# Part C of a two-layer attention kernel: the residual's matmuls become transposes, padding is filled on another engine, weights are loaded at another step

## The chip, the core and the metric

The kernel runs on one core of one Trainium2 chip. The metric is the device time of one execution in microseconds (us), from the first to the last instruction with what lies around them. The engines are TensorE (PE, with its weight loads listed apart as PEld), VectorE (DVE), ScalarE (ACT), GpSimd (POOL) and SyncE (SP), which here only issues DMAs. Each runs its own instructions in order and waits on semaphores for the others.

## What is computed

Four images of 56 x 56 positions with 256 channels go through two pre-normalised layers. `_gn` is a group norm over 32 groups. Part C of the kernel holds the projection `@ w_proj` of layer 0, its residual addition, and all of layer 1.

```
# layer 0
n = _gn(x); q, k, v = split(n @ w_qkv)            # 8 heads of 32
x = x + softmax((q*s) @ (k*s).T) @ v @ w_proj      # s = 32 ** -0.25
# layer 1, within each row of 56 positions
n = _gn(x); f = n @ Wf + bf; g = n @ Wg + bg; h = n @ Wh + bh
x = x + sigmoid(f @ g.T) @ h
```

## The kernel before

Three parts run one after the other. Part A normalises x and makes q, k and v; part B is the attention of layer 0, and most of the time; part C is the rest. The change touches part C alone, `part_c`.

Part C cuts each image into 7 chunks of 448 positions (8 rows of 56), so there are N = 28 chunks. Every engine walks through steps s = 0 to 38. At step s chunk s is projected, and chunk n = s - 9 (`BEHIND` = 9) is in layer 1, because the group norm of an image needs all seven of its chunks. Products of full precision are made of three one-pass products of a high and a low part (`three_passes`, lines 240 to 242), and so ACT casts a high part, and POOL (for `att`) or DVE (for `yn` and the weights) subtracts to get the low one.

What PE does at a step, in this order: `f_g(n)` (f and g), `scores(n-1)`, `weighted_h(n-2)` (the sigmoid weights times h, line 1336), at two steps of each image a tiny product for the group norm (`average_means`, `average_spread`, lines 198 and 217), `project(s)`, `h_rows(n)` and `residual(n-1)`. The result of a chunk lies in two banks, `bank_o[e]`. `residual` puts y into them, transposed: per chunk 2 banks x 2 x 2 = 8 plain fp32 matmuls with y as the stationary operand and the 128 x 128 identity as the moving one (line 1293). Only the first of a bank has `start`. At the next step but one `weighted_h` adds to what is there, and ACT copies the sum out to `z`, from which SP stores it (four DMAs).

Who feeds `project(s)`: SP loads `att` (3 buffers, AR) and `xT` (4 buffers) three steps ahead; load s+3 waits until POOL has split chunk s. ACT casts `att_high` once `att` has landed, POOL subtracts to `att_low` (line 1431), and PE starts. DVE then adds x to get y (line 1464) and takes its statistics (line 1469).

The start of part C, which the change touches: POOL first fills the padding columns of `y`, `yn_high`, `yn_low` and `fg` with zeros (lines 1436 and 1437). PE waits for that (`padded`) and for the first part of the weights before its first product. The weights and biases of layer 1 come in seven DMAs (`load_rest`, lines 1239 to 1245), issued at SP's step 3. ACT casts these weights at its step 5 (line 1414), after it has waited for all seven, and ahead of `split_att(6)`; DVE makes their low part at its step 6, ahead of the mean of the first image. PE needs them at step 9. The profile does not name the buffers, so the casts of chunks 0, 1, 2 and on are told apart by their order.

Of the kernel before, what the change touches and what calls it, by code (L numbers as in the profile page):

```python
# [30 lines left out]
F32 = mybir.dt.float32  # L31
# [10 lines left out]
SIDE = 56  # L42
# [4 lines left out]
CW = 448  # L47
# [84 lines left out]
START = 1  # L132
# [1000 lines left out]
def part_c(nc, k, B, d, w_proj, Wf, bf, Wg, bg, Wh, bh, out):  # L1133
# [6 lines left out]
    ROW, ROWS, QUADS = 64, 8, 2  # L1140
    with ExitStack() as ctx:
# [5 lines left out]
        def sem(name, by="SP"):  # L1147
            sems[by].append(ctx.enter_context(nc.semaphore("c_" + name)))
            return sems[by][-1]
# [29 lines left out]
        att_split_high, att_split = sem("att_split_high", "ACT"), sem("att_split", "POOL")  # L1179
        yn_split_high, yn_split = sem("yn_split_high", "ACT"), sem("yn_split", "DVE")  # L1180
        p_done, y_done, normed = sem("p_done", "PE"), sem("y_done", "DVE"), sem("normed", "DVE")
        y_added, pads, padded = sem("y_added", "PE"), sem("pads", "POOL"), sem("padded", "POOL")
        fg_done, fg_read, s_done = sem("fg_done", "PE"), sem("fg_read", "ACT"), sem("s_done", "PE")
        sig_done = sem("sig_done", "ACT")
        h_done, h_read = sem("h_done", "PE"), sem("h_read", "DVE")
# [33 lines left out]
        with nc.Block() as block:  # L1219
            @block.sync  # L1220
            def _(sp):
                for s in sems["SP"]:
                    sp.sem_inc(s, START)

                def load_att(n):
                    b, c = divmod(n, NC)
                    sp.wait_ge(att_split, START + prior(n, AR))
                    sp.dma_start(att[:, n % AR], d["att"][b, :, :, cols(c)].rearrange("g p t -> p g t")) \
                        .then_inc(att_loaded[n % AR], 16)

                def load_x(n):
                    b, c = divmod(n, NC)
                    sp.wait_ge(normed, START + CH * prior(n, YR))
                    sp.wait_ge(y_done, START + CH * prior(n, XR))
                    sp.dma_start(xT[:, n % XR], d["xT"][b, :, :, cols(c)].rearrange("h p t -> p h t")) \
                        .then_inc(x_loaded[n % XR], 16)

                def load_rest():
                    sp.dma_start(w_all[:, :, FG:FG + CK], Wf.rearrange("(h p) n -> p h n", p=P)).then_inc(w_loaded, 16)
                    sp.dma_start(w_all[:, :, FG + CK:H_], Wg.rearrange("(h p) n -> p h n", p=P)).then_inc(w_loaded, 16)  # L1240
                    sp.dma_start(w_all[:, :, H_:], Wh.rearrange("(h p) n -> p h n", p=P)).then_inc(w_loaded, 16)  # L1241
                    sp.dma_start(bias_fg[0:CK], bf.rearrange("(p a) -> p a", a=1)).then_inc(w_loaded, 16)
                    sp.dma_start(bias_fg[CK:], bg.rearrange("(p a) -> p a", a=1)).then_inc(w_loaded, 16)
                    for e in range(2):
                        sp.dma_start(bias_h[:, e, :], bh.rearrange("(a n) -> a n", a=1).broadcast_to([P, C])) \
                            .then_inc(w_loaded, 16)

                def store(n):
                    b, c = divmod(n, NC)
                    sp.wait_ge(z_done, START + 2 * (n + 1))  # L1250
                    for e in range(2):
                        for kk in range(2):
                            sp.dma_start(out_rows[b, c, kk, :, e], z[kk * ROW:kk * ROW + SIDE, n % 2, e]) \
                                .then_inc(z_stored[n % 2], 16)

                sp.dma_start(w_all[:, :, 0:C], w_proj.rearrange("(h p) n -> p h n", p=P)).then_inc(wp_loaded, 16)
                for n in range(3):
                    load_att(n)
                    load_x(n)
                for s in range(N + BEHIND + 2):  # L1260
                    if s + 3 < N:
                        load_att(s + 3)
                        load_x(s + 3)
                    if s == 3:
                        load_rest()
                    if s > BEHIND + 1:
                        store(s - BEHIND - 2)
                for i in range(2):
                    sp.wait_ge(z_stored[i], START + 64 * (N // 2))

            @block.tensor
            def _(pe):
# [14 lines left out]
                def residual(n):  # L1287
                    for e in range(2):
                        pe.wait_ge(z_done, START + max(0, 2 * n + e - 1))
                        for q in range(QUADS):  # L1290
                            for ch in range(CH):
                                at_cols = slice(q * C + ch * P, q * C + (ch + 1) * P)
                                last = nc.tensor.matmul(bank_o[e][:, at_cols], pair(y[:, n % YR, ch, e], q),  # L1293
                                                        k["ident"][:], start=q == 0 and ch == 0, stop=False)
                    last.then_inc(y_added, 1)

                def f_g(n):
# [41 lines left out]
                    last.then_inc(o_done, 1)  # L1339

                pe.wait_ge(w_split, START + 2)
                pe.wait_ge(padded, START + 1)
                for s in range(N + BEHIND + 2):
                    n = s - BEHIND
                    b = after_last(s, 2)
                    if b is not None:
                        pe.wait_ge(sig_done, START + max(0, n - 1))
                        gn[b % 2].average_spread(pe, b // 2)
                    if s == BEHIND:
                        pe.wait_ge(w_split, START + 4)  # L1350
                    if 0 <= n < N:
                        f_g(n)
                    if b is not None:
                        pe.wait_ge(gn[b % 2].var_done, START + 2 * (b // 2) + 2)
                    if 0 <= n - 1 < N:
                        scores(n - 1)
                    if 0 <= n - 2 < N:
                        weighted_h(n - 2)
                    b = after_last(s, 1)
                    if b is not None:  # L1360
                        pe.wait_ge(sig_done, START + max(0, n))
                        gn[b % 2].average_means(pe, b // 2)
                    if s < N:
                        project(s)
                    if 0 <= n < N:
                        h_rows(n)
                    if 0 <= n - 1 < N:
                        residual(n - 1)

            @block.scalar  # L1370
            def _(act):
# [36 lines left out]
                for s in range(N + BEHIND + 2):  # L1408
                    n = s - BEHIND
                    if 0 <= n < N:  # L1410
                        evacuate_fg(n)
                    if s == 5:
                        act.wait_ge(w_loaded, START + 16 * 7)
                        nc.scalar.copy(w_high[:, :, FG:], w_all[:, :, FG:]).then_inc(w_split, 1)
                    if 0 <= n + 1 < N:
                        split_yn(n + 1)
                    if 0 <= n - 1 < N:
                        sigmoid(n - 1)
                    if 0 <= n - 2 < N:
                        results(n - 2)  # L1420
                    if s + 1 < N:
                        split_att(s + 1)

            @block.gpsimd
            def _(pool):
                for s in sems["POOL"]:
                    pool.sem_inc(s, START)

                def split_att(n):
                    pool.wait_ge(att_split_high, START + n + 1)  # L1430
                    nc.gpsimd.tensor_tensor(att_low[:, n % AR], att[:, n % AR], att_high[:, n % AR].bitcast(F32),  # L1431
                                            ALU.subtract).then_inc(att_split, 1)

                for t in (y[:].rearrange("p n h e r t -> p n h (e r) t"), yn_high[:], yn_low[:]):
                    rows = t.rearrange("p n h r t -> p (n h r) t")
                    nc.gpsimd.memset(rows[:, :, SIDE:ROW].bitcast(F32), 0.0).then_inc(pads, 1)
                nc.gpsimd.memset(fg[:, :, :, CW:CW + ROW - SIDE], 0.0).then_inc(pads, 1)
                split_att(0)
                pool.wait_ge(pads, START + 4)
                pool.sem_inc(padded, 1)  # L1440
                for s in range(N + BEHIND):
                    b = after_last(s, 2)
                    if b is not None:
                        gn[b % 2].rstd(pool, b // 2)
                    if s + 1 < N:
                        split_att(s + 1)

            @block.vector
            def _(dve):
# [43 lines left out]
                                        ALU.add).then_inc(h_read, 1)  # L1493

                split_w(slice(0, FG), 1)
                for s in range(N + BEHIND + 1):
                    n = s - BEHIND
                    b = after_last(s, 2)
# [11 lines left out]
                        gn[b % 2].spread(dve, b // 2)  # L1510
                    if s < N:
                        add_residual(s)
                    if s == 6:
                        split_w(slice(FG, WN), 3)


# [39 lines left out]
```

## Time and profile before

| | us |
|---|---|
| median of 3 runs | 3101.18 (3100.49 to 3102.91) |
| the profiled execution | 3100.91 |
| its span, first to last instruction | 3099.1 |
| part C in the span | from 2763 to 3099 |
| PE busy | 2995.5 (97%) |

In the rows below times are microseconds from the start of the span unless a column says ns. A row of a timeline gives the start, the length, the engine (SPq is SP's queue of DMAs), the line, the operation, output and inputs, and in brackets how long the engine had been idle and what ended it. Matmuls overlap with the next one, so the distance between two starts is what one costs, not its length. "x16" merges sixteen records; a plain fp32 matmul leaves two records.

### The profile page before, as it was taken

To read this page: it belongs to the slowest core of one execution; us is meant where nothing else is said; L and a number is where in the kernel's file an instruction comes from. 1 tells how busy PE (TensorE), PEld (TensorE's weight loads), DVE (VectorE), ACT (ScalarE), POOL (GpSimd) and SP (SyncE) were. 2 spreads that over 40 slices of the span, in tenths; PEclk is the share of its full clock that TensorE was granted. 3 is DMA by queue.
4 is the path that set the end of the run, shared out by engine and by line. 5 is a ranking of instruction groups with operands and counts; after the bars stand their busy time and mean duration, and the time that the engine had idled before them with its cause. 6 is when DMAs were issued, how large, how long until landed. Compare 5 with 4: busy or idle time off the path is not lost. (4 is left out here: it accounts for less than half of the span.)

```text
span 3099.1 us, 77224 instructions
## 1 busy us (share of the span) xinstructions
PE 2995.5 (97%) x32636; PEld 1415.8 (46%) x32636; DVE 2777.6 (90%) x1999; ACT 2718.4 (88%) x3446; POOL 432.2 (14%) x590
## 2 busy tenths in 40 slices
PE   7998999999999999999999999999999999968999
PEld 6886333333333333333333333333333333327887
DVE  5764999999999999999999999999999999965553
ACT  5555999999999999999999999999999999953443
POOL 2222011111111111111111111111111111123210
PEclk9999999999999999999999999999999999978999
DMA  8878432243323333323432343224322333235422
GB/s 301 308 296 307 127 56 55 58 110 58 59 63 105 53 59 91 78 54 59 102 68 55 53 121 61 47 52 120 59 49 55 53 61 58 42 87 168 132 90 67
DMA packets 144449, 302.08 MB, mean 97 GB/s; under 512 B 19732, under 2 KB 116464, under 8 KB 143088
## 3 DMA queue, kind: packets, MB, share of 16 engines
q1 hardware_dynamic: 119472, 207.72, 19.6%
q0 software_dynamic: 24640, 89.53, 17.9%
q8 instruction: 253, 4.15, 0.6%
q14 instruction: 84, 0.69, 0.1%
HBM read 117.67 MB, written 103.81 MB: 71 GB/s over the span
## 5 line engine op out<-in xcount | busy, mean ns | idle before, releaser
L957 ACT ACTIVATE b_prob<-b_scores 128x448 f32<-128x448 f32 (+1 forms) x2800 | 2379.2, 918 | 19.7 <-PE b_scores L780 16.7
L790 PE MATMUL b_out<-b_prob,b_v_st 128*32 128x448 f32 x11200 | 1342.6, 551 | 0.8 <-ACT b_att L845 0.6
L780 PE MATMUL b_scores<-b_q_st,b_k_st 32*128 32x448 f32 x16800 | 1235.8, 395 | 14.4 <-DMA b_k_st<-k_scratch 11.0
L780 PEld LDWEIGHTS b_scores<-b_q_st,b_k_st 32*128 32x128 f32 x16800 | 694.1, 183 | 1057.5 <-ACT b_prob L957 929.1
L839 DVE TENSOR_TENSOR b_other<-b_other,b_prob 128x1792 f32<-128x1792 f32 x560 | 1130.7, 2019 | 5.9
L839 DVE TENSOR_TENSOR b_total<-b_total,b_prob 128x1792 f32<-128x1792 f32 x560 | 1127.6, 2014 | 0.5 <-ACT b_prob L957 0.5
L790 PEld LDWEIGHTS b_out<-b_prob,b_v_st 128*32 128x32 f32 x11200 | 227.6, 108 | 437.0 <-issue 426.9
L1076 POOL DMA_DIRECT2D b_total<-b_prob x55 | 46.6, 848 | 1223.2 <-ACT b_prob L957 1179.4
L1389 ACT ACTIVATE c_fg<-c_bank,c_bias_fg 32x448 f32<-32x448 f32 x56 | 35.0, 626 | 146.2 <-PE c_bank L242 145.5
L835 DVE TENSOR_TENSOR b_total<-b_prob 128x1792 f32<-128x1792 f32 x56 | 113.1, 2019 | 14.6 <-ACT b_prob L957 14.6
L576 DVE SCALAR_TENSOR_TENSOR a_parts<-a_bank,a_parts 128x448 fp32r<-128x448 f32 x112 | 69.8, 623 | 62.3 <-ACT a_parts L473 62.3
L1100 POOL DMA_DIRECT2D b_inv<-inv_scratch x220 | 109.4, 503 | 116.2 <-DMA inv_scratch<-b_inv_few 108.7
L835 DVE TENSOR_TENSOR b_other<-b_prob 128x1792 f32<-128x1792 f32 x56 | 113.4, 2025 | 6.9 <-ACT b_prob L957 6.7
L1485 DVE TENSOR_TENSOR c_yn_low<-c_yn,c_yn_high 128x896 fp32r<-128x896 f32 x28 | 30.6, 1092 | 90.2 <-ACT c_yn_high L1383 90.2
L1095 POOL DMA_DIRECT2D inv_scratch<-b_inv_few x55 | 31.0, 564 | 482.6 <-DVE b_inv_few L1018 482.6
L240 PE MATMUL a_bank<-a_xn_high,a_w_high 128*128 128x448 f32 x224 | 86.3, 385 | 10.1 <-POOL a_xn_low L516 9.8
L473 ACT ACTIVATE a_parts<-a_bank 128x448 fp32r<-128x448 f32 x112 | 60.9, 544 | 28.4 <-PE a_bank L242 21.8
L241 PE MATMUL a_bank<-a_xn_low,a_w_high 128*128 128x448 f32 x224 | 82.4, 368 | 0.0
L242 PE MATMUL a_bank<-a_xn_high,a_w_low 128*128 128x448 f32 x224 | 82.4, 368 | 0.0
L1431 POOL TENSOR_TENSOR c_att_low<-c_att,c_att_high 128x896 fp32r<-128x896 f32 x28 | 59.2, 2121 | 156.5 <-ACT c_att_high L1378 144.9
L240 PE MATMUL c_bank<-c_att_high,c_w_high 128*128 128x448 f32 x112 | 46.8, 418 | 35.4 <-POOL c_att_low L1431 33.8
L1090 POOL DMA_DIRECT2D b_inv_few<-sums_scratch x55 | 31.3, 569 | 319.0 <-DMA sums_scratch<-b_sums 319.0
(141 smaller groups left out, 2081.5 us busy)
## 6 DMA issues: line engine op xcount, KB each, us to landing
b_total<-b_other POOLq DMA_DIRECT2D x55, 896.0 KB, 7.0
q_scratch<-a_parts SPq DMA_DIRECT2D x56, 448.0 KB, 7.3
k_scratch<-a_parts SPq DMA_DIRECT2D x56, 448.0 KB, 7.3
b_q_st<-q_scratch SPq DMA_DIRECT2D x56, 448.0 KB, 3.5
b_total<-b_prob POOLq DMA_DIRECT2D x55, 448.0 KB, 6.6
a_x_in<-in_x SPq DMA_DIRECT2D x28, 448.0 KB, 7.5
xT_scratch<-a_xT SPq DMA_DIRECT2D x4, 3136.0 KB, 10.3
att_scratch<-b_att SPq DMA_DIRECT2D x56, 224.0 KB, 1.9
```

Source lines behind the costliest of these rows:

```text
L240: nc.tensor.matmul(out, lh, rh, start=first, stop=False)
L241: nc.tensor.matmul(out, lh, rl, start=False, stop=False)
L242: return nc.tensor.matmul(out, ll, rh, start=False, stop=last)
L473: nc.scalar.activation(parts[:, n, 0, :], bank_q[i % 3][:, 0:CW], ACT.Copy, scale=SCALE) \
L576: v.scalar_tensor_tensor(out=parts[:, n, 1, :], in0=bank_q[i % 3][:, 0:CW], scalar=SCALE, in1=parts[:, n, 0, :].bitcast(F32), op0=ALU.mult ...
L780: last = nc.tensor.matmul(scores[:, bank_of(side, h), 0:CW], k_st[g][ks][rows, cols], q_st[rows, slot, qs, :], start=n == 0, stop=n == len ...
L790: last = nc.tensor.matmul(out_ps[h * HD:(h + 1) * HD, 0:CW], v_st[g][:, kt, h * HD:(h + 1) * HD], prob[:, ring, h, :], start=kt == 0, stop ...
L835: nc.vector.tensor_tensor(out, prob[:, ring(kt - 1)], prob[:, ring(kt)], ALU.add).then_inc(added, 1)
L839: nc.vector.tensor_tensor(out, out, prob[:, ring(kt)], ALU.add).then_inc(added, 1)
L957: nc.scalar.activation(prob[0:m, n % RING, to, :], scores[0:m, of, 0:CW], ACT.Exp, bias=-SHIFT) \
L1100: pool.dma_start(inv[h * HD:(h + 1) * HD, :], d["inv"][u, h:h + 1].broadcast_to([HD, CW])) \
L1431: nc.gpsimd.tensor_tensor(att_low[:, n % AR], att[:, n % AR], att_high[:, n % AR].bitcast(F32), ALU.subtract).then_inc(att_split, 1)
```

## The change

`residual` issues the same 8 products per chunk with `is_transpose=True`. The fills of the padding move from POOL to DVE, behind DVE's first split of weights, and PE waits for them at step 9 where it waited ahead of step 0. `load_rest` moves from SP's step 3 to step 0, the cast of those weights on ACT from step 5 to 6, and their subtraction on DVE from step 6 to 7.

```diff
@@ SP
-                    if s == 3:
+                    if s == 0:
                         load_rest()
@@ PE, residual(n)
                                 last = nc.tensor.matmul(bank_o[e][:, at_cols], pair(y[:, n % YR, ch, e], q),
-                                                        k["ident"][:], start=q == 0 and ch == 0, stop=False)
+                                                        k["ident"][:], start=q == 0 and ch == 0, stop=False,
+                                                        is_transpose=True)
@@ PE, before and in the loop over s
                 pe.wait_ge(w_split, START + 2)
-                pe.wait_ge(padded, START + 1)
...
                     if s == BEHIND:
                         pe.wait_ge(w_split, START + 4)
+                        pe.wait_ge(padded, START + 4)
@@ ACT
-                    if s == 5:
+                    if s == 6:
                         act.wait_ge(w_loaded, START + 16 * 7)
@@ POOL
-                for t in (y[:].rearrange("p n h e r t -> p n h (e r) t"), yn_high[:], yn_low[:]):
-                    rows = t.rearrange("p n h r t -> p (n h r) t")
-                    nc.gpsimd.memset(rows[:, :, SIDE:ROW].bitcast(F32), 0.0).then_inc(pads, 1)
-                nc.gpsimd.memset(fg[:, :, :, CW:CW + ROW - SIDE], 0.0).then_inc(pads, 1)
                 split_att(0)
-                pool.wait_ge(pads, START + 4)
-                pool.sem_inc(padded, 1)
@@ DVE
                 split_w(slice(0, FG), 1)
+                for t in (y[:].rearrange("p n h e r t -> p n h (e r) t"), yn_high[:], yn_low[:]):
+                    rows = t.rearrange("p n h r t -> p (n h r) t")
+                    v.memset(rows[:, :, SIDE:ROW].bitcast(F32), 0.0).then_inc(padded, 1)
+                v.memset(fg[:, :, :, CW:CW + ROW - SIDE], 0.0).then_inc(padded, 1)
...
-                    if s == 6:
+                    if s == 7:
                         split_w(slice(FG, WN), 3)
```

On POOL, at the start of part C. Each row is an instruction in program order with what it waits for; `ISA` is an instruction without operands that the program places ahead of the first subtraction.

```order
-L1436 MEMSET c_y 128x192x8
-L1436 MEMSET c_yn_high 128x48x8
-L1436 MEMSET c_yn_low 128x48x8
-L1437 MEMSET c_fg 32x4x8
-L1431 ISA
-L1431 TENSOR_TENSOR c_att_low<-c_att,c_att_high 128x896 [waits c_att_split_high]
```

```order
+L1425 UNCONDITIONAL_BRANCH [waits barrier_Pool_Activation_PE_DVE_SP_gather]
+L1432 ISA
+L1432 TENSOR_TENSOR c_att_low<-c_att,c_att_high 128x896 [waits c_att_split_high] x9
```

The four fills are gone, and `ISA` stands first.

On SP, the loads that come after those of chunks 0, 1 and 2. The first two rows are the loads of chunk 3; rows with a minus stood there before.

```order
 L1228 DMA c_att<-att_scratch 128x2x448 [waits c_att_split]
 L1235 DMA c_xT<-xT_scratch 128x2x448 [waits c_y_done,c_normed]
-L1228 DMA c_att<-att_scratch 128x2x448 [waits c_att_split]
-L1235 DMA c_xT<-xT_scratch 128x2x448 [waits c_y_done,c_normed]
-L1228 DMA c_att<-att_scratch 128x2x448 [waits c_att_split]
-L1235 DMA c_xT<-xT_scratch 128x2x448 [waits c_y_done,c_normed]
-L1228 DMA c_att<-att_scratch 128x2x448 [waits c_att_split]
-L1235 DMA c_xT<-xT_scratch 128x2x448 [waits c_y_done,c_normed]
 L1239 DMA c_w_all<-in_L_conv_Wf 128x2x32
 L1240 DMA c_w_all<-in_L_conv_Wg 128x2x32
```

The loads of chunks 4, 5 and 6 now stand behind the seven of the second layer's weights and biases.

On ACT, around the cast of the second layer's weights: before, behind the cast of chunk 5.

```order
3848 L1378 CAST c_att_high<-c_att 128x896 [waits c_p_done,c_att_loaded2]
3849 L1414 CAST c_w_high<-c_w_all 128x2x320 [waits c_w_loaded]
3850 L1378 CAST c_att_high<-c_att 128x896 [waits c_p_done,c_att_loaded0]
3851 L1378 CAST c_att_high<-c_att 128x896 [waits c_p_done,c_att_loaded1]
```

And now:

```order
3848 L1379 CAST c_att_high<-c_att 128x896 [waits c_p_done,c_att_loaded2]
3849 L1379 CAST c_att_high<-c_att 128x896 [waits c_p_done,c_att_loaded0]
3850 L1415 CAST c_w_high<-c_w_all 128x2x320 [waits c_w_loaded]
3851 L1379 CAST c_att_high<-c_att 128x896 [waits c_p_done,c_att_loaded1]
```

The cast of chunk 6 (`c_att_loaded0`) now stands ahead of the weights', which needs all seven loads.

## Rows read from the trace of the kernel before

**Rows 1.** Page, busy time of each engine

```profile
PE 2995.5 (97%) x32636; PEld 1415.8 (46%) x32636; DVE 2777.6 (90%) x1999; ACT 2718.4 (88%) x3446; POOL 432.2 (14%) x590
```

**Rows 2.** Windows, part C: length, busy PE, PEld, DVE, ACT, POOL, clock, DMA, GB/s

```profile
2763.00:2826.00 63.00, 31.20 (x112) 26.78 (x113) 22.66 (x45) 11.39 (x13) 21.88 (x15) 0.67 0.58 189
2826.00:3013.00 187.00, 184.28 (x1615) 158.65 (x1615) 104.48 (x184) 80.85 (x128) 41.62 (x21) 1.00 0.38 119
3013.00:3099.00 86.00, 79.29 (x811) 66.63 (x809) 31.60 (x54) 33.34 (x58) 0.69 (x1) 0.99 0.22 65
```

**Rows 3.** Timeline of PE, one step from residual to residual

```profile
2903.01 1.95 PE L1293 MATMUL c_bank<-ident,c_y 128*128 128x128 f32 x16
...
2904.99 0.36 PE L241 MATMUL c_bank<-c_yn_low,c_w_high 128*64 128x448 f32 x1
2905.20 0.36 PE L242 MATMUL c_bank<-c_yn_high,c_w_low 128*64 128x448 f32 x1
...
2913.10 1.95 PE L1293 MATMUL c_bank<-ident,c_y 128*128 128x128 f32 x16
```

**Rows 4.** Timeline of PE, eight transposes of part A among other products

```profile
144.15 0.93 PE L358 MATMUL a_bank<-ident,a_x_in 112*128 112x112 f32 x8
...
145.06 0.28 PE L241 MATMUL a_bank<-a_w_low,a_xn_high 128*128 128x256 f32 x1
145.17 0.28 PE L242 MATMUL a_bank<-a_w_high,a_xn_low 128*128 128x256 f32 x1
```

**Rows 5.** Timeline of POOL at the start of part C

```profile
2766.88 1.38 POOL L1436 MEMSET c_y<- 128x1536 f32 x1 [15.27 <-POOLq L865]
...
2768.91 0.11 POOL L1437 MEMSET c_fg<- 32x32 f32 x1
2780.63 6.16 POOL L1431 TENSOR_TENSOR c_att_low<-c_att,c_att_high 128x896 fp32r<-128x896 f32 x3 [11.60 <-issue]
```

**Rows 6.** Timeline of PE: chunks 4, 5, 6 begin; mean; after chunk 7

```profile
2795.15 0.44 PE L240 MATMUL c_bank<-c_att_high,c_w_high 128*128 128x448 f32 x1
...
2797.65 0.42 PE L240 MATMUL c_bank<-c_att_high,c_w_high 128*128 128x448 f32 x1
...
2807.49 0.74 PE L240 MATMUL c_bank<-c_att_high,c_w_high 128*128 128x448 f32 x1 [7.19 <-POOL c_att_low L1431]
...
2815.00 0.56 PE L198 MATMUL c_bank<-c_moments,group_avg 128*128 128x2 f32 x2 [3.05 <-DVE c_moments L193]
...
2820.05 0.42 PE L217 MATMUL c_bank<-c_var,group_avg 128*128 128x2 f32 x2
```

**Rows 7.** Timeline of ACT: cast of chunk 5, then of the second layer's weights

```profile
2793.80 0.94 ACT L1378 CAST c_att_high<-c_att 128x896 fp32r<-128x896 f32 x1 [2.59 <-DMA c_att<-att_scratch]
2803.72 0.72 ACT L1414 CAST c_w_high<-c_w_all 128x640 fp32r<-128x640 f32 x1 [8.98 <-DMA c_bias_h<-in_L_conv_bh]
```

**Rows 8.** Timeline of SP's queue: chunk 3's x; first of seven; behind them

```profile
2783.17 0.41 SPq L1235 DMA_DIRECT2D c_xT<-xT_scratch  x1
...
2793.91 0.47 SPq L1239 DMA_DIRECT2D c_w_all<-in_L_conv_Wf  x1
...
2798.24 0.43 SPq L1228 DMA_DIRECT2D c_att<-att_scratch  x1
```

**Rows 9.** DMA view, first and second att load behind the seven: us to landing

```profile
c_att<-att_scratch SPq DMA_DIRECT2D x1, 448.0 KB, 6.6
...
c_att<-att_scratch SPq DMA_DIRECT2D x1, 448.0 KB, 8.0
```

**Rows 10.** Timeline of DVE, the low part of the second layer's weights

```profile
2813.59 0.81 DVE L1456 TENSOR_TENSOR c_w_low<-c_w_all,c_w_high 128x640 fp32r<-128x640 f32 x1
```

**Rows 11.** Windows view, columns as in rows 2: transposes among products; a short fall

```profile
100.00:150.00 50.00, 48.77 (x295) 41.83 (x294) 35.06 (x65) 36.52 (x71) 12.54 (x6) 1.00 1.05 384
...
224.07:227.48 3.41, 3.41 (x18) 3.41 (x17) 0.93 (x5) 0.37 (x1) 0.00 (x0) 0.50 0.00 0
```

**Rows 12.** Groups view of PE from 7.5 to 18.6: busy us, mean ns

```profile
L358 PE MATMUL a_bank<-ident,a_x_in 112*128 112x112 f32 x48 | 10.5, 400 | 0.6 <-DMA a_x_in<-in_x 0.2
```

More of the change, by code:

```diff
@@ L1181, in part_c @@
         p_done, y_done, normed = sem("p_done", "PE"), sem("y_done", "DVE"), sem("normed", "DVE")
-        y_added, pads, padded = sem("y_added", "PE"), sem("pads", "POOL"), sem("padded", "POOL")
+        y_added, padded = sem("y_added", "PE"), sem("padded", "DVE")
         fg_done, fg_read, s_done = sem("fg_done", "PE"), sem("fg_read", "ACT"), sem("s_done", "PE")
```

## The prediction

> **What bounds the kernel now.** I read the page first, then the windows of part C, and then the timelines of the places that the change touches. PE is busy 97% of the span [rows 1], and parts A and B are not touched. In part C the reader should see three stretches [rows 2]. From 2826 to 3013 PE is busy 184.28 of 187.00 us at the full clock, while DVE is busy 104.48 and ACT 80.85: PE is the bound, and what is taken out of its instructions comes off the end. From 3013 on there is no projection left and PE still does 79.29 of 86.00, of which the last few us are the last copy and store. From 2763 to 2826 PE is busy only 31.20 of 63.00 us, at a mean clock of 0.67: here waits are the bound, and a saved wait counts only as far as the next one allows.
>
> **Part 1: the residual.** A step lasts 10.09 us, from 2903.01 to 2913.10 [rows 3]. The 16 records of the residual's 8 matmuls run from 2903.01 to the second product behind them at 2904.99; the one 448-column product between them costs 0.21, as the next does (2904.99 to 2905.20), which leaves 1.77 us per chunk, or 0.22 per matmul. What a transpose of fp32 costs is shown in part A, where the same kind of instruction, data stationary and identity moving, runs among other products at the full clock [rows 4]: one record each, 8 of them from 144.15 to 145.06, less 0.12 for the product between (as from 145.06 to 145.17), so 0.79 us, or 0.099 each. Those move 112 columns, these 128. If the price is by instruction, 8 cost 0.79; if it is by column, 0.79 x 128/112 = 0.90. I take 0.89, near the second end, since 0.099 for 112 columns is half of what 0.22 for 128 would be at 112 (0.19), so it looks like the same work by column, once instead of twice. The saving is 1.77 - 0.89 = 0.88 us per chunk, x 28 = 24.7, call it 25; by the cheaper end 0.98 x 28 = 27.4.
>
> Does it stay saved? The step becomes 9.2 us. Nothing else is near that: DVE needs 104.48 us for the 18.5 steps from 2826 to 3013, 5.6 each, ACT 4.4. f_g, whose end starts the fg copy, the yn cast, and DVE's subtraction, moves earlier with everything else. In the last steps, where there is no projection, DVE (31.60 us of 86.00) and ACT (33.34) have even more room beside PE's 79.29 [rows 2]. I cost lost cover at nothing.
>
> The Trainium skill says in its page TensorE: Matmul & The Clock Gate, section Terms, that the transpose mode is 4 times faster for fp32. By that 8 would cost 1.77/4 = 0.44 and the saving would be 37 instead of 25. The rows speak against it, 0.099 for 112 columns being half of the plain price and not a quarter.
>
> **Part 2: the start of part C.** Four changes act on one chain.
>
> *(a) The fills.* On POOL they run from 2766.88 to 2769.02, and then 11.60 us pass, put down to "issue" and not to a cast, before the first subtraction at 2780.63 [rows 5]. An instruction without operands stands there in the program, behind the fills. I take it that this is what lasts, and that it starts as soon as the fills are gone: 2.1 us earlier, at the low end nothing, if it ends by something else (the loads in flight). PE's first product needs that subtraction (6.16 for three, so it ends at 2782.7), so PE starts 2.1 us earlier. The fills on DVE: no fp32 fill of this size on DVE is in the trace; on POOL the four take 2.1 us, and DVE has nothing to do until PE's first result, which cannot come before the subtraction ends, some 10 us after the weights are split. Even at three times the price they are covered, so nothing. PE's new wait for them at step 9 is long met.
>
> *(b) The stall at step 6.* PE waits 7.19 us ahead of chunk 6, until 2807.49 [rows 6]. The timeline of ACT shows why: ACT sits 8.98 us in front of the weights' cast until the last bias has landed at 2803.7 [rows 7], with chunk 6's cast queued behind it. With the loads issued nine or ten us earlier and that cast moved behind chunk 6's, this wait is gone.
>
> *(c) What is late next.* SP issues the seven loads from 2793.91 to 2798.24, 4.3 us, and the att load behind them needs 6.6 us to land, the next 8.0 [rows 8, 9], since they queue behind the biases. Now it is chunk 4's load that stands there. SP starts the seven when chunk 3's x load is out, at 2783.17 + 0.41 - 2.1 = 2781.5, ends at 2785.8, and chunk 4 lands at 2792.4. Cast 0.94 [rows 7], subtraction 2.1 and 0.3 for the semaphores: PE can start chunk 4 at 2795.7. It started it at 2795.15 before [rows 6]; so the 2.1 of (a) is lost again there and PE, done with chunk 3 at about 2792.5, waits some 3 us. Chunks 5 and 6 follow without a wait (5, issued at about 2786.8, lands by 2794.8). At the full clock a projection costs 2.5 us (2795.15 to 2797.65), at half clock some 4.5 (2815.00 to 2820.05 with the two products for the mean) [rows 6]. I expect half the clock for a time after that wait, as after the 3.05 us of idle before 2815.00 [rows 6], with chunk 4 at 4.5, chunk 5 at 2.8, chunk 6 at 2.5: it ends at 2805.6 where it ended at 2815.00 - 3.05 = 2811.95, 6.4 earlier. At the full clock throughout it would end at 2803.1, 8.9 earlier.
>
> *(d) The low part of the weights* leaves the path to the mean of image 0, 0.81 us [rows 10], and goes in front of the variance, also on the path, one step later: nothing. The projection of chunk 7, at half clock before, gets back up to 2 us if the clock has held, perhaps 0.8 if not.
>
> Sum for the start: 6.4 + 0.8 = about 7 with the half clock, 8.9 + 2 = 11 with the full one; I take 8, nearer the first. Ends: 3.3, if (a) brings nothing and chunks 4 to 7 all run at half clock; 13.5, if chunk 4's load lands in time, so that the 2.1 of (a), the wait of 7.19 and its half clock (2 for chunk 6, 2 for chunk 7) are all gained.
>
> **The sum.** 3100.91 - 25 - 8 = 3067.9 for the profiled execution; the median of the runs stands 0.3 above that execution, so 3068.
>
> **Rivals.**
> 1. *The load of chunk 4 lands in time.* The queue might be quicker with fewer loads in flight. Against it: the same seven stand right in front. Start 13.5, time 3101 - 25 - 13.5 = 3062.5.
> 2. *The start gives little*, because (a) brings nothing and the wait ahead of chunk 4 costs the clock longer. Start 3.3: 3073.
> 3. *A quarter instead of half*, as the skill's rule would have it: 0.44 per chunk, saving 37: 3101 - 37 - 8 = 3056. Against it: 0.099 of rows 4.
> 4. *The transposes take as long as the matmuls*, that is the instruction still makes two passes, because its output is to be accumulated upon. Only the start is gained: 3093. Against it: the transposes of rows 4 leave one record each; the sum onto it is a matter of later instructions.
> 5. *The clock falls in the even stretch: slower.* Transposes may not hold the clock up. For it: 48 transposes alone, from 7.5 to 18.6, never got faster than about 0.22 us each (10.5 us for 48) [rows 12], twice the 0.099 of part 1. The same page of the Trainium skill, section Part 4: PE-mode transpose, says that transposes don't count as PE being busy for the clock; the row agrees. The price: one fall such as that at 224.07 lasts 3.41 us at 0.50 [rows 11] and costs 1.7. If every step had one, 28 x 1.7 = 48 would be lost and the time were 3068 + 48 = 3116; from 20 steps of 28 on the change is a loss. Against it: in part A 8 transposes stand in every 2.2 us or so (0.79 of it) and the clock stays at 1.00 from 100 to 150 [rows 11]; here it is 0.89 in 9.2, the rest without a gap.
>
> **How the numbers follow.** Forecast 0.68, rival 1 0.12, rival 2 0.09, rival 3 0.05, rival 4 0.02, rival 5 0.03, and 0.01 for no change by a mixture. The forecast's own spread is 3065 to 3071. The range reaches over rivals 1 and 2 with the ends of both terms: low 3101.2 - 27.4 - 13.5 = 3060, high 3101.2 - 24.7 - 3.3 = 3073, and I give 1 us more at each end for what a change of mode between transposes and products may cost or not: 3059 to 3074. It leaves out rivals 3 to 5. A measurement of this kernel tells 0.2%, 6 us, from no change. Faster by more than that is all but rival 5 and the mixture: 0.96; within it 0.01; slower 0.03.
>
> **What would show it.** In the profile after: the residual's line with 224 records instead of 448; from its first record to the f_g behind it 0.8 to 0.9 us; a step of 9.2 us in the even stretch, clock 1.00, PE busy 98% of it, as now. POOL's first subtraction at about 2778.5. ACT's cast of the second layer's weights without a wait. A wait of PE for chunk 4 of about 3 us, ended by POOL. The first f_g at 2818 instead of 2826. Wrong would be: steps longer than 9.3 or shorter than 8.9; a granted clock under 1.00 after 2826; a POOL start at 2780.6 as before; no wait ahead of chunk 4, or a much longer one; the time outside 3059 to 3074.

## The result and the profile after

| | before | changed |
|---|---|---|
| median, us | 3102.05 (3100.49 to 3103.34, 4 runs) | 3062.44 (3057.48 to 3064.04, 4 runs) |
| the profiled execution | 3100.91 | 3057.48 |
| its span | 3099.1 | 3055.7 |
| SP's first load of part C to the first f_g | 58.86 | 44.01 |
| the first f_g to the end of the span | 273.1 | 246.7 |

The ratio of the times is 0.987, interval 0.9853 to 0.9887: 39.6 us less. The forecast was 3068, the range 3059 to 3074.

Parts A and B are the same code, but they end at slightly different times in each execution: SP's first load of part C is issued at 2767.16 before and at 2765.01 here, and between 2764.2 and 2770.7 in the executions below. So all of part C is counted from that load. The 43.4 us between the two spans are 2.15 from parts A and B, 14.9 up to the first f_g, and 26.4 behind it.

PE's share on the page, which answers to [rows 1]:

```profile
PE 2963.7 (97%) x32412; PEld 1386.4 (45%) x32412; DVE 2780.0 (91%) x2003; ACT 2718.2 (89%) x3446; POOL 430.3 (14%) x586
```

It has 31.8 us less of PE and 224 fewer instructions than before. The windows view of part C answers to [rows 2] (length, busy time of PE, PEld, DVE, ACT, POOL, granted clock, DMA share, GB/s), the first row from the start to the first f_g:

```profile
2762.00:2809.00 47.00, 26.75 (x112) 23.01 (x113) 25.05 (x49) 11.49 (x13) 20.07 (x11) 0.80 0.74 254
2809.00:2986.00 177.00, 174.44 (x1541) 148.34 (x1544) 108.68 (x193) 81.72 (x130) 41.46 (x21) 1.00 0.41 128
2986.00:3055.00 69.00, 62.95 (x668) 51.09 (x657) 27.30 (x45) 32.44 (x57) 0.69 (x1) 0.99 0.25 74
```

In the middle PE is again busy 174.44 of 177.00 us at the full clock: still the bound, and DVE has 108.68. In the first row the 112 PE instructions take 26.75 where they took 31.20.

The residual in PE's timeline, which answers to [rows 3], and the f_g copy of the same and the next step on ACT:

```profile
2823.47 1.04 PE L1293 MATMUL c_bank<-ident,c_y 128*128 128x128 f32 x8
2824.26 0.44 PE L240 MATMUL c_bank<-c_yn_high,c_w_high 128*64 128x448 f32 x1
2824.54 0.37 PE L241 MATMUL c_bank<-c_yn_low,c_w_high 128*64 128x448 f32 x1
2824.75 0.37 PE L242 MATMUL c_bank<-c_yn_high,c_w_low 128*64 128x448 f32 x1
```

```profile
2825.76 1.28 ACT L1390 ACTIVATE c_fg<-c_bank,c_bias_fg 32x448 f32<-32x448 f32 x2 [3.46 <-PE c_bank L242]
2834.96 1.28 ACT L1390 ACTIVATE c_fg<-c_bank,c_bias_fg 32x448 f32<-32x448 f32 x2 [4.76 <-PE c_bank L242]
2844.14 1.27 ACT L1390 ACTIVATE c_fg<-c_bank,c_bias_fg 32x448 f32<-32x448 f32 x2 [4.76 <-PE c_bank L242]
```

There are 8 records where there were 16. From 2823.47 to 2824.54, less 0.21 for the product between, is 0.86 us where it was 1.77. `weighted_h` adds to this bank at the very next step, not at the next but one. A step is 9.2 long (2834.96 to 2844.14) where it was 10.1.

The start on POOL and on DVE, which answers to [rows 5]:

```profile
2769.73 1.34 DVE L1493 MEMSET c_y<- 128x1536 f32 x1 [0.27 <-issue]
...
2771.82 0.09 DVE L1494 MEMSET c_fg<- 32x32 f32 x1
```

```profile
2772.04 6.20 POOL L1432 TENSOR_TENSOR c_att_low<-c_att,c_att_high 128x896 fp32r<-128x896 f32 x3 [21.70 <-issue]
```

The first subtraction starts 7.03 us behind SP's first load, where it was 13.47. The fills take 2.2 us on DVE, 2769.73 to 2771.91, and nobody waits for them. The same places as in [rows 6] on PE:

```profile
2774.21 0.71 PE L240 MATMUL c_bank<-c_att_high,c_w_high 128*128 128x448 f32 x1 [19.43 <-POOL c_att_low L1432]
...
2789.02 0.47 PE L240 MATMUL c_bank<-c_att_high,c_w_high 128*128 128x448 f32 x1 [3.03 <-POOL c_att_low L1432]
...
2799.39 0.35 PE L198 MATMUL c_bank<-c_moments,group_avg 128*128 128x2 f32 x2 [2.56 <-DVE c_moments L193]
...
2804.91 0.73 PE L240 MATMUL c_bank<-c_att_high,c_w_high 128*128 128x448 f32 x1 [2.46 <-DVE c_spread L222]
...
2809.02 0.37 PE L240 MATMUL c_bank<-c_yn_high,c_w_high 128*64 128x448 f32 x1
```

There is no wait of 7 us for chunk 6 any more, and a new one of 3.03 for chunk 4 (2789.02). The row behind that wait is short, 0.47: the clock did not fall there. It fell at 2804.91, for chunk 8. On ACT the cast of the second layer's weights (line 1415), which sat for 8.98 us in [rows 7], runs with no idle time ahead of it:

```profile
2785.88 0.94 ACT L1379 CAST c_att_high<-c_att 128x896 fp32r<-128x896 f32 x1 [6.07 <-DMA c_att<-att_scratch]
...
2791.45 0.72 ACT L1415 CAST c_w_high<-c_w_all 128x640 fp32r<-128x640 f32 x1
```

**The start, taken apart.** One window from PE's first product to the first f_g splits the path: what lies ahead of it, PE's idle time in it, and its busy time. The 112 to 113 instructions are the same, so busy time differs by the clock alone. Before, and then after:

```profile
2782.94:2826.02 43.08, 31.21 (x112) 26.77 (x113) 21.98 (x44) 7.96 (x9) 17.44 (x10) 0.75 0.65 206
```

```profile
2774.21:2809.02 34.81, 26.77 (x113) 22.99 (x113) 22.26 (x44) 9.00 (x10) 17.92 (x10) 0.90 0.78 266
```

Ahead of the first product 15.79 us became 9.20 (6.6 less), idle time 11.87 became 8.04 (3.8 less), busy time 31.21 became 26.77 at a mean clock of 0.90 instead of 0.75 (4.4 less). Together 14.9. The idle time is three waits: 7.19, 3.05 and 1.62 before, 3.03, 2.56 and 2.46 now.

### The profile page after: what moved, and what is told of

It reads as the page before. It is cut to its first block and busy times, and to the rows that moved or that the text cites. A ratio compares the mean times of both kernels' runs of the same rounds, so it can differ in the third digit from the quotient of the medians.

```text
span 3055.7 us, 76774 instructions
## 1 busy us (share of the span) xinstructions
PE 2963.7 (97%) x32412; PEld 1386.4 (45%) x32412; DVE 2780.0 (91%) x2003; ACT 2718.2 (89%) x3446; POOL 430.3 (14%) x586
## 5 line engine op out<-in xcount | busy, mean ns | idle before, releaser
L240 PE MATMUL a_bank<-a_xn_high,a_w_high 128*128 128x448 f32 x224 | 86.5, 386 | 10.1 <-POOL a_xn_low L516 9.8
L516 POOL TENSOR_TENSOR a_xn_low<-a_xn,a_xn_high 128x896 fp32r<-128x896 f32 x28 | 59.3, 2120 | 76.8 <-ACT a_xn_high L454 76.8
```

The lines of the kernel that those rows point to most:

```text
L240: nc.tensor.matmul(out, lh, rh, start=first, stop=False)
```

## The experiments

A ratio is to the kernel before on the same chip, and has its interval where more than one execution was timed.

**The transposes alone**, on the kernel before:

```diff
-                                                        k["ident"][:], start=q == 0 and ch == 0, stop=False)
+                                                        k["ident"][:], start=q == 0 and ch == 0, stop=False,
+                                                        is_transpose=True)
```

> The kernel before with is_transpose=True in residual and nothing else. My theory: one pass instead of two, 0.86 us for the 8 of a chunk (after's trace: 2823.47 to 2824.54 less 0.21) where it was 1.77, 28 x 0.91 = 25.5 us less: 3076 to 3078. Rival A (most of the gain of 40 us sits here, the start gave only what was forecast, 8): 32 less, 3070. Rival B (the clock or a wait takes part of it back when the start is as before): under 20 less, over 3082.

3075.4 us (3074.38 to 3077.79) against 3101.53, ratio 0.9916 (0.99 to 0.9933): 26.1 less.

**All but the transposes**: the changed kernel without `is_transpose=True`.

> The changed kernel with the residual's matmuls plain again. My theory: the start of part C gives 14 us, since the sum of this and the run before must be the 40 of the whole: 3087 to 3089. Rival A (the start gives 8, as forecast): 3094. The first subtraction on POOL comes about 7 us behind SP's first load of part C (7.0 in the changed kernel, 13.5 before).

3084.95 us (3083.2 to 3086.42), ratio 0.9946 (0.993 to 0.9963): 16.6 less. The two halves sum to 42.7, the whole gave 39.6. The intervals are some 5 us wide to each side, so no interaction can be read from it. By the medians the start is worth 13.5 (39.6 less 26.1) to 16.6 us. From f_g to the end this kernel takes 272.8 us, as before (273.1): the start does nothing behind f_g, and the 26.1 between 272.8 and 246.7 are the transposes.

**The start in halves**: on the kernel before, first only the moved loads, casts and subtraction of the weights, then only the fills.

```diff
-                    if s == 3:
+                    if s == 0:
                         load_rest()
...
-                    if s == 5:
+                    if s == 6:
                         act.wait_ge(w_loaded, START + 16 * 7)
...
-                    if s == 6:
+                    if s == 7:
                         split_w(slice(FG, WN), 3)
```

> The kernel before with only the seven loads at SP's step 0, ACT's cast at step 6 and DVE's split at step 7; the fills stay on POOL. My theory: the first subtraction stays at 13.5 us behind SP's first load, PE's wait of 7.19 us ahead of chunk 6 is gone, a wait of 3 us or more for chunk 4 comes in its place and the clock may fall after it: 6 to 9 us less than before, 3093 to 3096. Rival (the order of the loads is what let the first subtraction come early): 12 to 14 less and the first subtraction at 7 us.

> The kernel before with only the four fills moved from POOL to DVE and PE's wait on them at step 9. Theory 1 (what lasts 11.60 us behind the fills runs in 7 when it is over before SP's loads fill the DMA engines): first subtraction 7.0 us behind SP's first load, everything behind it 6.4 earlier, 3095 to 3097. Theory 2 (it merely starts 2.1 us earlier, as I forecast, and the rest of the 8.6 us seen after came from elsewhere): 11.4 us behind SP's first load, 3100.

Loads only: 3094.09 us (3089.62 to 3097.49, 7 runs), ratio 0.997 (0.9959 to 0.9982), 7.4 less. Fills only: 3095.73 us (3091.58 to 3098.66, 10 runs), ratio 0.9979 (0.9969 to 0.9988), 5.8 less. Both help by themselves; their sum, 13.2, is below the 16.6 of both together by no more than the intervals allow. In the timeline of the first, POOL starts as late as before, in the second early. POOL in the kernel with the loads alone:

```profile
2769.47 0.11 POOL L1437 MEMSET c_fg<- 32x32 f32 x1
2782.11 6.18 POOL L1431 TENSOR_TENSOR c_att_low<-c_att,c_att_high 128x896 fp32r<-128x896 f32 x3 [12.53 <-issue]
```

And in the one with the fills alone, where SP's first load is at 2768.16:

```profile
2775.47 6.30 POOL L1431 TENSOR_TENSOR c_att_low<-c_att,c_att_high 128x896 fp32r<-128x896 f32 x3 [22.86 <-issue]
```

That is 14.40 against 7.31 us behind the first load. The fills took 2.1 us of POOL. In the three executions with fills on POOL and all loads at once the subtraction starts 12.81, 13.47 and 14.40 us behind SP's first load, in the nine without fills and without a hold of the loads at 7.03 to 7.47: over 5 us forward, not 2.1. PE in the fills-only kernel still waits 7.00 for chunk 6 (7.19 before), so those microseconds are not lost again in the old order.

**Why 6 and not 2?** Two theories: the instruction `ISA` takes longer when it starts among SP's loads, or it is the fills ahead of it that make it long. In both kernels SP now waits, behind the load of chunk 0's `att`, until POOL has split chunk 0, so that only the projection's weights and that one `att` are in flight meanwhile.

```diff
                 for n in range(3):
                     load_att(n)
+                    if n == 0:
+                        sp.wait_ge(att_split, START + 1)
                     load_x(n)
```

> The kernel before (fills on POOL), but SP issues only the first layer's weights and chunk 0's att, then waits until POOL has split chunk 0 before it loads anything else. Theory 1 (the instruction behind the fills is slowed by the loads in flight): the first subtraction comes 7 to 8 us behind the last fill and no longer 11, so 9 to 10 us behind SP's first load instead of 13.5. Theory 2 (its length depends only on what stands ahead of it on POOL): still 11 behind the last fill. The whole time gets worse or stays, since chunks 1 and 2 load late.

> The changed kernel with the same hold of the loads. Theory 1: the first subtraction comes a little earlier than the 7.0 us behind SP's first load, 5.5 to 7, as there is less in flight still. Theory 2: 7.0 again.

On the kernel before, with its fills still on POOL:

```profile
2770.98 0.12 POOL L1439 MEMSET c_fg<- 32x32 f32 x1
2778.42 2.06 POOL L1433 TENSOR_TENSOR c_att_low<-c_att,c_att_high 128x896 fp32r<-128x896 f32 x1 [7.32 <-issue]
```

7.32 us behind the same fills, where it was 11.60, and 10.94 and 12.53 in two other executions with the loads in flight. So it is the loads and not the fills. On the changed kernel the subtraction starts 7.23 us behind SP's first load, no earlier than without the wait, and not at 5.5 to 7 as expected. POOL enters part C 0.28 us ahead of SP's first load, as the first fill at 2766.88 and SP's load at 2767.16 show for the kernel before; counted from there, 7.03 is again 7.3. With no fills ahead of it the instruction starts ahead of the crowd, and has its short time already: in its first 2.00 us the DMA engines are busy 0.17 of the time and move 44 GB/s in the changed kernel, against 1.03 and 345 GB/s in the kernel before (both by the windows view). Traffic at its start is not enough by itself, though: with the loads held back on the kernel before, the projection's weights and one `att` give 0.82 and 287 GB/s in those 2 us, then nothing, and the gap is 7.32 all the same. How much traffic it takes, and at which moment, these runs don't say. Both kernels with held loads came out a little slower, 3106.03 and 3065.77 us in one run each.

**Chunk 4's wait.** Three kernels take it away. First all seven loads ahead of chunk 3's:

```diff
+                load_rest()
                 for s in range(N + BEHIND + 2):
                     if s + 3 < N:
                         load_att(s + 3)
                         load_x(s + 3)
-                    if s == 0:
-                        load_rest()
```

> The changed kernel with the seven loads issued right after those of chunks 0 to 2, ahead of SP's first wait. My theory of chunk 4 (its att load queues behind the biases): the biases now land by the time chunk 3 is asked for, PE's wait of 3.0 us ahead of chunk 4 goes, and the time falls by 2 to 4 us, 3058 to 3060. Rival: more loads in flight lengthen the start on POOL as in the kernel before, the first subtraction comes at 9 to 11 us instead of 7, and the time is the same or 2 us worse.

3063.21 us (3062.79 to 3066.7), ratio 0.9877 (0.986 to 0.9893). PE's waits for `att` are 0.57 and 0.74 in place of 3.03, and the time is that of the changed kernel, not the 2 to 4 us less that were expected: the first f_g stands 44.3 us behind SP's first load, as before the edit (44.0), since idle time fell to 6.3 but busy time rose to 28.6 at a mean clock of 0.85.

Then the four loads of biases at SP's step 5 on a semaphore of their own, which ACT and DVE await ahead of their first use:

```diff
+                    if s == 5:
+                        load_biases()
...
-                        act.wait_ge(w_loaded, START + 16 * 7)
+                        act.wait_ge(w_loaded, START + 16 * 3)
...
                 def evacuate_fg(n):
+                    if n == 0:
+                        act.wait_ge(bias_loaded, START + 16 * 4)
```

> The changed kernel with only the three weight loads at SP's step 0 and the four bias loads at step 5, behind a semaphore of their own that ACT and DVE first wait on at step 9 and 10. My theory (the small and broadcast loads hold the queue, not the weights): chunk 4's att lands in about 5 us instead of 7.4, PE's wait ahead of it falls from 3.0 to 0 to 1 us, and the chunks at steps 8 and 9 have slack for the biases: 3 us less, 3059. Rival (any load in front of chunk 4's delays it): the wait stays over 2 us and so does the time.

3060.82 us (3057.34 to 3062.93), ratio 0.9862 (0.9846 to 0.9879). And that together with the three loads of weights ahead of chunk 3's:

> The changed kernel with the three weight loads ahead of SP's loop, behind those of chunks 0 to 2, and the four bias loads at step 5 with a semaphore of their own. Theory: both waits of PE, for chunk 4 and for chunk 3's late load, go below 0.5 us, and part C is 2 to 3 us shorter than in the changed kernel: 3057 to 3060. Rival: what is left at the start is the chain of casts, subtractions and the mean of the first image, and the time is the same as the changed kernel's, within 1 us.

3060.51 us (3059.1 to 3063.68), ratio 0.9864 (0.9848 to 0.988). The last is 2 us under the changed kernel, which the intervals can't tell from nothing. The windows from first product to f_g show where the removed wait went; for the biases late, with the clock's fall in it, and then for both, with two falls later on:

```profile
2778.68:2813.12 34.44, 28.82 (x112) 24.86 (x113) 22.51 (x44) 9.03 (x10) 18.52 (x10) 0.80 0.83 268
2803.60:2813.80 10.20, 7.85 (x23) 6.73 (x22) 6.10 (x11) 1.78 (x2) 2.44 (x2) 0.50 0.52 189
```

```profile
2779.95:2811.94 31.99, 26.97 (x113) 23.28 (x113) 22.13 (x44) 9.83 (x11) 18.12 (x10) 0.88 0.85 292
...
2859.60:2863.00 3.40, 3.40 (x11) 3.00 (x10) 1.25 (x6) 1.13 (x2) 2.10 (x1) 0.52 0.44 135
2992.80:2996.10 3.30, 3.30 (x17) 3.30 (x18) 0.75 (x5) 0.42 (x1) 0.00 (x0) 0.52 0.45 139
```

The idle time did fall, from 8.0 to 5.6 and 5.0. In the first the clock then stood at half for 10.2 us, and busy time rose from 26.77 to 28.82. In the second f_g is 41.3 us behind SP's first load, 2.7 earlier than in the changed kernel, but the clock fell twice more later, and its part C is 291.0 us long, the changed kernel's 290.7, where 2 to 3 us less were expected.

**The changed kernel again**, beside the next two, to see how much one execution of it differs from another:

> The changed kernel again, for a second profile and a firmer median. 3060 to 3064. Parts A and B, which are the same code in all, end at different times from execution to execution (SP's first load of part C at 2764.2 to 2769.2 in the traces so far). Theory: part C alone, from that load to the end, is what the change moved: 291 us in the first trace of the changed kernel, where the clock stayed full after the wait for chunk 4; 291 to 296 here, the longer ones where it fell. Rival: the spread of the changed kernel (3057 to 3064) is in part C, and the start is at 2765 again.

3061.88 us (3058.41 to 3065.49) against 3102.66, ratio 0.9866 (0.985 to 0.9883). In this profile the window from first product to f_g is

```profile
2779.18:2817.01 37.83, 29.30 (x112) 25.45 (x113) 22.34 (x44) 9.00 (x10) 17.88 (x10) 0.83 0.74 244
```

First product 9.49 us behind SP's first load, idle 8.53, busy 29.30: f_g at 47.3 instead of 44.0, and 2.5 of the 3.3 us are busy time of the same instructions at a lower clock. From f_g on it is 246.7 both times. So two profiles of the same start differ by 3 us.

**More transposes.** y is added to the result twice and four times, by the same instructions:

```diff
-                        for q in range(QUADS):
+                        for i in range(2 * QUADS):
+                            q = i % QUADS
...
-                                                        k["ident"][:], start=q == 0 and ch == 0, stop=False,
+                                                        k["ident"][:], start=i == 0 and ch == 0, stop=False,
```

> The changed kernel with every transpose of the residual issued twice, the second adding to the bank (so y enters the result twice). My theory: PE is the bound in every step of the even stretch and the tail, so the 8 extra cost 0.86 us x 28 = 24 us: 3085 to 3088. Rival (something else is now as late as PE, so that part of a longer PE is free, and part of the saving was cut off by it): under 15 us more, under 3077.

> The changed kernel with every transpose of the residual issued four times, adding up, 3.4 us of transposes on end in each step. If transposes hold the clock up as other products do: 3 x 24 = 72 us more, 3134, granted clock 1.00 in the even stretch. If they count for nothing (my rival of the falling clock): the clock falls to 0.50 for a time in many steps, each fall costing about 1.7 us, 3150 to 3180, and the windows view shows less than 1.00 between steps 10 and 28.

Twice: 3086.83 us (3085.57 to 3088.26), 25.0 over the changed kernel's 3061.88. Four times (`4 * QUADS`): 3137.6 us in one run, 75.7 over it. Behind f_g the two take 271.1 and 321.5 us, 24.4 and 74.8 more than 246.7, that is 0.87 and 0.89 for each 8 per chunk. PE's timeline of the fourfold one, residual to residual:

```profile
2902.75 3.66 PE L1294 MATMUL c_bank<-ident,c_y 128*128 128x128 f32 x32
2906.16 0.44 PE L240 MATMUL c_bank<-c_yn_high,c_w_high 128*64 128x448 f32 x1
2906.44 0.36 PE L241 MATMUL c_bank<-c_yn_low,c_w_high 128*64 128x448 f32 x1
...
2914.55 3.66 PE L1294 MATMUL c_bank<-ident,c_y 128*128 128x128 f32 x32
```

3.48 us of transposes in a step of 11.80, 0.109 each, and the clock in its windows:

```profile
2820.00:2872.00 52.00, 50.91 (x462) 44.65 (x461) 26.02 (x46) 20.54 (x32) 9.62 (x5) 1.00 0.37 117
2872.30:2875.70 3.40, 3.40 (x11) 2.99 (x10) 1.34 (x6) 1.23 (x2) 2.10 (x1) 0.50 0.45 136
2876.00:3100.00 224.00, 221.82 (x2061) 195.41 (x2060) 97.32 (x170) 79.86 (x132) 27.63 (x15) 1.00 0.26 81
```

One fall. What PE did ahead of it was wait:

```profile
2871.78 0.39 PE L198 MATMUL c_bank<-c_moments,group_avg 128*128 128x2 f32 x2 [1.09 <-ACT c_weights L1397]
```

The 32 transposes of that step come only at 2878.97, when the clock is up again. With nearly a third of PE's time in transposes the clock holds, and rival 5 asked for 20 falls of 28 steps where there is one. The two late falls of the kernel with weights ahead and biases late, whose rows are above, stand behind the same wait, though its transposes are those of the changed kernel:

```profile
2858.98 0.38 PE L198 MATMUL c_bank<-c_moments,group_avg 128*128 128x2 f32 x2 [1.09 <-ACT c_weights L1401]
```

```profile
2992.31 0.38 PE L198 MATMUL c_bank<-c_moments,group_avg 128*128 128x2 f32 x2 [1.09 <-ACT c_weights L1401]
```

This wait comes three times behind the first f_g in every one of the fourteen profiles. Behind 10 of these 42 waits the clock was at half for 3.4 us, and it fell nowhere else behind the first f_g; behind 32, all six of the two profiles of the changed kernel among them, it held. The kernels with plain products have 4 falls behind 15 such waits, those with transposes 6 behind 27. So the falls go with the wait, and come without transposes as well.

## Why the prediction was right, and where it was not

The time is in the range, and 5.6 us under the forecast. That is in part luck. The start gave 14.9 us in the profiled execution, where 8 was forecast and 13.5 was the most allowed for, and that execution, 3057.48, lies below the range. The median lies in it; in the second profile, of a longer execution, the start is worth 11.5. By its steps:

**The residual, 25 us: right.** 0.86 us per chunk where 0.89 was forecast, 25.5 us in all, 26.1 between the parts behind f_g with and without it, 26.1 by the transposes alone. That is 0.107 for each, or 0.109 in the fourfold kernel: between the 0.099 of a price by instruction and the 0.113 of one by column, so the forecast was right to lie between them, and neither rule is exact. Nothing else in the step took its place.

**(a), the fills: this step failed.** It said that the instruction behind the fills keeps its 11.60 us and only starts 2.1 earlier. It starts 2.1 earlier and is also 4.3 shorter: 7.3 us, since it no longer begins in the middle of SP's burst of loads (at 2769.02 four of the seven were out, and the rest followed within 1.4 us). PE's first product came 6.6 us earlier, not 2.1. The prediction had named "the loads in flight" as something that might end the gap, and drew from it a lower end of nothing; it did not ask what the same loads do to the instruction if it starts ahead of them, so its upper end was too low. SP's load of chunk 3 waits for this subtraction, and so the whole queue of loads moved with it. What is lost again at chunk 4 is what was forecast: chunk 4 starts 24.01 us behind SP's first load where it was 27.99, so 2.6 of the 6.6 are gone (2.1 and 0.6 in the forecast), and the 4.5 that nobody had counted came through.

**(b), the wait for chunk 6: right.** The 7.19 us are gone, and ACT's cast has no wait ahead of it. (The loads were to come "nine or ten us earlier"; by the prediction's own times in (c) it is 12.4, and counted from SP's first load it became 16.7. Nothing else was worked out from it.)

**(c), the new wait for chunk 4: right in size, wrong in the clock.** 3.03 us were measured (1.92 to 3.51 in the other kernels with that order of loads) where some 3 were forecast. PE's idle time fell by 3.8 us; 7.19 less 3 is 4.2. The half clock behind that wait did not come in this profile; in the second one it came 1.6 us behind the end of the wait of 3.51, and lasted 3.4. The prediction took one case of a thing that varies: PE's busy time up to f_g was 26.77 and 29.30 us for the same instructions. With the full clock the prediction had 11 for the start; 4.5 more from (a) make 15.5, and 14.9 were measured in this profile, 11.5 in the second.

**(d), the low part of the weights: nothing**, as said: PE's wait for the mean went from 3.05 to 2.56, that for the spread from 1.62 to 2.46. The "up to 2 us" of chunk 7 came, 4.6 to 2.6 us (2799.61 to 2802.17), as the clock had held; chunk 8 ran at half clock instead.

**The ends.** The upper end of 13.5 adds terms that sum to 13.3. The lower one of 3.3 doesn't follow from its conditions: with nothing from (a) chunk 4 starts at 2797.8, three projections at 4.5 end at 2811.3, and that is 0.7 earlier than 2811.95. So rival 2 should have stood near 3075 and the range have reached past it; the measured time is on the other side.

**The rivals.** 1 gave 3062.5, almost the median, but by a mechanism that did not happen: chunk 4's load was late. That number agrees by chance, and the row at 2789.02 tells. 2 (the start gives little) falls with the 16.6 of the start alone. 3 and 4 fall by 0.107 a transpose against 0.22 for the plain product: half, neither a quarter nor the same. The Trainium skill's "4× faster for FP32" (TensorE: Matmul & The Clock Gate, section Terms) is not what this kernel's records show. 5, the clock, falls by the windows after, 1.00 from 2809 to 2986, and by the fourfold kernel. What spoke for it in [rows 12] stands, though. Before the change, 40 of part A's first 56 transposes, and the first products behind them:

```profile
9.51 9.13 PE L358 MATMUL a_bank<-ident,a_x_in 112*128 112x112 f32 x40 [0.20 <-DMA a_x_in<-in_x]
...
30.45 0.57 PE L241 MATMUL a_bank<-a_xn_low,a_w_high 128*128 128x448 f32 x1
30.83 0.57 PE L242 MATMUL a_bank<-a_xn_high,a_w_low 128*128 128x448 f32 x1
```

All 56 transposes, from 5.77 to 18.64, stay at 0.22 us or more each, twice their price at the full clock. The products behind them come 0.38 apart at first, and 0.21 apart from 33.00 on, as at the full clock. The column of the granted clock says 1.00 for all of this, for the products at 0.38 too, so at the beginning of the program it can't decide anything. The Trainium skill's rule (TensorE: Matmul & The Clock Gate, section Part 4: PE-mode transpose), that transposes don't count as PE being busy for the clock, agrees with these rows. It is not refuted by the fourfold kernel, since seven tenths of a step are other products there; but it costs nothing in part C, at four times the transposes.

**What stays open.** What the instruction ahead of POOL's first subtraction does in its 7.3 us is in no record. The Trainium skill says (GPSIMD Engine Reference, section 2.1 Instruction dispatch) that the first call of a freshly loaded POOL kernel also pays about 6 us for its code to be loaded. 7.3 us is near that. Whether it is such a load no run here shows: in the 11.6 us of the kernel before the DMA view lists packets of the queue of SP's loads alone, and none of the two queues that it calls instruction. Nor do these runs say what decides where the clock falls in the start, or behind which of the waits of 1.09 us.

## What to carry to other kernels

A gap that a trace puts down to "issue" can belong to an instruction that it doesn't show, and its length need not be fixed, here 7.3 or 10.9 to 12.5 us: when work ahead of it goes away, ask what it will now overlap with. A full-precision addition of a transposed tile into a bank that later products accumulate on cost half as a transpose, 0.86 against 1.77 us for 8. When a wait of a few microseconds is taken away from a stretch with gaps, read PE's idle and busy time apart, in more than one execution, before the gain is believed: the clock can take back as much.

## What was not expected of the hardware

POOL's first subtraction of part C comes 7.3 us after the last fill when one load of 448 KB and one of 256 KB are in flight (one execution), and 10.9 to 12.5 us when it stands in the middle of a burst of six. Begun just ahead of that burst it takes 7.3 to 7.8, if POOL is free 0.28 us ahead of SP's first load as in the kernels with fills. A load of that size lands in 3.5 us alone, and in some 6 in that crowd. The same 112 instructions of PE took between 26.7 and 32.3 us by the granted clock; in the changed kernel and its variants with the loads not held back it was 26.7 to 29.3, a spread as large as most of the waits that tell them apart. A wait of only 1.09 us, three times a kernel, was followed within 1 us by 3.4 us at half clock in 10 cases of 42, with plain products as with transposes.
